# An AdaLN block on one core: new places for SyncE's transposing DMAs and for parts of GpSimd's, ScalarE's and TensorE's work

## What was changed

SyncE issues y's transposing DMA ahead of the read of m's rows (before, behind it), and x's moments and rows ahead of the result's store and of x1's transposing DMA (before, behind both). GpSimd does chunk 5's low part ahead of y's inverse deviation. ScalarE has another order in slot 1 and in slot 13, the one slot with output (O) and without attention (A), which `closing` names: there y's affine step of the slot before stands behind the first ReLU, and `z_high` behind the second. TensorE does `hidden` of 2 to 6, not 2 to 4, ahead of `attn_out` in slot 1.

```diff
--- before.py
+++ after.py
@@ -439,22 +439,22 @@
                     planes_to_memory(s + A)
                 if live(s, B):
                     statistics_out("m", s + B)
+                if live(s, A):
+                    planes_to_tokens(s + A)
                 if live(s, B):
                     statistics_in("m", s + B)
-                if live(s, A):
-                    planes_to_tokens(s + A)
                 if live(s, O):
                     x1_to_memory(s + O)
                 if live(s, A):
                     statistics_out("y", s + A)
                     statistics_in("y", s + A)
+                if live(s, S):
+                    statistics_out("x", s + S)
+                    statistics_in("x", s + S)
                 if live(s, E):
                     store(s + E, (p + E) % RING)
                 if live(s, O):
                     x1_to_tokens(s + O)
-                if live(s, S):
-                    statistics_out("x", s + S)
-                    statistics_in("x", s + S)
 
             first_slot()
             slots(sp, slot)
@@ -528,10 +528,10 @@
                     x1_upper_plane(s)
                 if live(s, 0):
                     low(s, 4)
+                if live(s, 0):
+                    low(s, 5)
                 if live(s, A):
                     inverse_std("y", s + A)
-                if live(s, 0):
-                    low(s, 5)
                 if live(s, 0) and not ends(s):
                     low(s, 6)
                 if live(s, S):
@@ -728,15 +728,16 @@
 
             def slot(s, p):
                 if s == 1:
-                    for k in range(2):
+                    for k in range(3):
                         hidden(s, k)
+                    hidden_relu(s, 3)
                     affine_y(s - 1)
-                    hidden_relu(s, 2)
-                    hidden_relu(s, 3)
+                    hidden_square(s, 3)
+                    hidden_relu(s, 4)
                     z_high(s)
-                    for k in range(2, 4):
-                        hidden_square(s, k)
-                        hidden_high(s, k)
+                    hidden_high(s, 3)
+                    hidden_square(s, 4)
+                    hidden_high(s, 4)
                 if ends(s):
                     hidden(s, 0)
                     hidden(s, 1, 2)
@@ -747,21 +748,29 @@
                         hidden_high(s, k - 1)
                     hidden_high(s, F - 1)
                     return
+                closing = live(s, O) and not live(s, A)
                 if live(s, 0) and s > 1:
                     hidden_relu(s, 0)
+                    if closing:
+                        affine_y(s - 1)
                     hidden_square(s, 0)
-                if live(s, A) and s > 1:
+                if closing:
+                    hidden_high(s, 0)
+                    hidden_relu(s, 1)
+                if live(s, O) and s > 1:
                     z_high(s)
-                if live(s, 0) and s > 1:
+                if closing:
+                    hidden_square(s, 1)
+                    hidden_high(s, 1)
+                    hidden(s, 2)
+                elif live(s, 0) and s > 1:
                     hidden_high(s, 0)
                     hidden(s, 1)
                     hidden(s, 2)
-                if live(s, O) and not live(s, A):
-                    z_high(s)
                 if live(s, A):
                     y_to_planes(s)
                 if live(s, 0):
-                    for k in range(4 if s == 1 else 3, 5):
+                    for k in range(5 if s == 1 else 3, 5):
                         hidden(s, k)
                 if live(s, A):
                     gating(s)
@@ -781,7 +790,7 @@
                 if live(s, B):
                     modulate_m(s, p)
                     m_high(s, p)
-                if live(s, A):
+                if live(s + 1, A):
                     affine_y(s)
 
             act.wait_ge(c_in, 16)
@@ -1328,7 +1337,7 @@
                     last_slot(s, p % 2)
                     return
                 q = p % 2
-                ahead = 5 if s == 1 else 3 if live(s, A) else 6
+                ahead = 7 if s == 1 else 3 if live(s, A) else 6
                 if live(s, 0):
                     hidden(s, q, 0)
                     hidden(s, q, 1)
```

## The computation

```python
mod = (silu(c) @ wmod).reshape(8, 6, 1, 256)          # shift, scale, gain of the two halves
sa, ca, ga, sb, cb, gb = (mod[:, i] for i in range(6))  # ga, gb held at least 0.25 from zero
h = layernorm(x) * (1 + ca) + sa
q, v = h @ Wq.T, h @ Wv.T
state = decay_scan(v, decay)                # state[t] = decay * state[t-1] + v[t], along a batch
y = layernorm(q * state) * ln_gamma + ln_beta
x = x + ga * ((y * silu(h @ Wg.T)) @ Wo.T)            # x1 below
h = layernorm(x) * (1 + cb) + sb                      # m below
drive = square(relu(h @ W_fc.T)) @ W_proj.T           # 256 -> 1024 -> 256
x = x + gb * spikes(drive) / 5                        # number of five thresholds that drive exceeds
```

## Where the time went without the edit

| what | value |
|---|---|
| time, median of 3 | 627.16 us |
| the profiled execution's own time | 633.99 us |
| span of its profile | 632.2 us |
| TensorE busy | 588.0 us (93%) |
| VectorE busy | 529.7 us (84%) |
| ScalarE busy | 423.0 us (67%) |
| GpSimd busy | 306.0 us (48%) |
| y's planes to memory, median from issue to landing | 2.8 us |
| y's transposing DMA, the same | 6.3 us |
| m's rows from memory, the same | 4.4 us |
| chain that ended last, largest part | y's transposing DMA, 12% |

### One profiled run, no edit

One profiled execution on the slowest core, in us unless ns is written; L12 is line 12 of the kernel. 1 busy time (PEld: TensorE's weight loads), 2 busy tenths in 40 slices (PEclk: granted clock), 3 DMA queues, 4 the chain that ended last, 5 costly groups with the idle time before them and its releaser, 6 DMA issues.

```text
span 632.2 us, 7235 instructions
## 1 busy us (share of the span) xinstructions
PE 588.0 (93%) x2465; PEld 456.6 (72%) x2465; DVE 529.7 (84%) x858; ACT 423.0 (67%) x577; POOL 306.0 (48%) x259
## 2 busy tenths in 40 slices
PE   8988999889989899999999899899999899889995
PEld 7866788667868686786868677686867678667774
DVE  4688879798899798899989898999989886767466
ACT  4444756666958586695858668585877848595760
POOL 2572636362637456263746536364754625362440
PEclk7989999899999999999999999999999989999999
DMA  9322153757564655647654665754464454412200
GB/s 348 135 84 101 34 201 96 206 120 214 133 165 154 150 166 125 208 135 176 172 128 171 146 176 134 222 144 110 179 168 136 110 133 135 100 55 79 68 33 33
DMA packets 91764, 88.21 MB, mean 140 GB/s; under 512 B 70096, under 2 KB 70096, under 8 KB 91472
## 3 DMA queue, kind: packets, MB, share of 16 engines
q1 hardware_dynamic: 91440, 86.96, 48.6%
q10 hardware_dynamic: 288, 0.79, 0.3%
HBM read 50.87 MB, written 22.72 MB: 116 GB/s over the span
## 4 chain that ended last, share of the span: by engine, by line
DVE 41%; DMA 21%; PE 18%; ACT 9%; POOL 7%; issue 4%; SPq 1%; DVEq 0%; POOLq 0%; ACTq 0%
DMA by_token<-y_planes 12%; PE drive L1241 7%; DMA stat_rows_m<-moments_m 5%; PE pair L1203 4%; DVE state L933 4%; DVE m L889 4%; DVE z_lo L979 4%; POOL by_token L493 4%; PE fc_ps L1203 3%; DVE h_lo L984 3%; DVE stats_y L868 3%; ACT m L662 3%; DVE spikes L925 3%; DVE m_lo L968 2%; DVE y L889 2%
## 5 line engine op out<-in xcount | busy, mean ns | idle before, releaser
L487 POOL TENSOR_TENSOR sq_lo<-hidden_f,sq_hi 128x512 fp32r<-128x512 f32 x111 | 162.7, 1478 | 155.5 <-ACT sq_hi L634 155.5
L1241 PE MATMUL drive<-sq_hi,proj_hi 128*128 128x512 f32 x256 | 105.2, 411 | 24.2 <-DVE sq_lo L989 12.9
L1203 PE MATMUL fc_ps<-m_hi,fc_hi 128*128 128x512 f32 x256 | 103.4, 404 | 6.1 <-ACT hidden_f L623 5.5
L1203 PE MATMUL fc_ps<-m_hi,fc_lo 128*128 128x512 f32 x256 | 102.1, 399 | 0.0
L1241 PE MATMUL drive<-sq_lo,proj_hi 128*128 128x512 f32 x256 | 102.1, 399 | 0.0
L1241 PE MATMUL drive<-sq_hi,proj_lo 128*128 128x512 f32 x256 | 102.0, 398 | 0.0
L623 ACT ACTIVATE hidden_f<-fc_ps 128x512 f32<-128x512 f32 x128 | 74.9, 586 | 39.3 <-PE fc_ps L1203 39.1
L1241 PEld LDWEIGHTS drive<-sq_hi,proj_hi 128*128 128x128 f32 x256 | 48.5, 190 | 48.3 <-POOL sq_lo L487 17.5
L634 ACT ACTIVATE sq_hi<-hidden_f 128x512 fp32r<-128x512 f32 x128 | 80.6, 631 | 3.8 <-DVE hidden_f L998 0.2
L1203 PE MATMUL fc_ps<-m_lo,fc_hi 128*128 128x512 f32 x256 | 82.4, 403 | 0.6
L630 ACT ACTIVATE hidden_f<-hidden_f 128x512 f32<-128x512 f32 x124 | 78.3, 632 | 3.8
(11 more groups left out here) (129 smaller groups left out, 1099.2 us busy)
## 6 DMA issues: line engine op xcount, KB each, us to landing
xt<-x_tok SPq DMA_DIRECT2D x16, 512.0 KB, 5.8
xc<-x_ch SPq DMA_DIRECT2D x16, 512.0 KB, 7.0
rows_m<-stat_rows_m SPq DMA_DIRECT2D x15, 512.0 KB, 4.4
out_ch<-x SPq DMA_DIRECT2D x15, 512.0 KB, 5.3
h<-x_ch SPq DMA_DIRECT2D x14, 512.0 KB, 6.2
rows_x<-stat_rows_x SPq DMA_DIRECT2D x14, 512.0 KB, 5.0
x_planes<-by_token SPq DMA_DIRECT2D x14, 512.0 KB, 3.2
y_planes<-by_token SPq DMA_DIRECT2D x13, 512.0 KB, 2.8
```

The costliest lines, as they stand in the source:

```text
L487: nc.gpsimd.tensor_tensor(sq_lo[:, k, :], sq[:, k % SQ, :], sq_hi[:, k, :].bitcast(F32), ALU.subtract).then_inc(sq_lo_ready, 1)
L1203: last = nc.tensor.matmul(out, w[:, columns:columns + P], x, start=i == 0, stop=i == n - 1)
L1241: last = nc.tensor.matmul(half(drive, j), w[:, k, j * P:(j + 1) * P], x[:, k, :], start=k == 0 and i == 0, stop=k == F - 1 and i == 2)
```

## Measured

The edit saved 4.0% of the run time.

With the change the kernel takes 602.51 us (median of 4 runs, 602.08 to 604.57) against 627.81 us before: a ratio of 0.9601, 95% interval [0.9565, 0.9637], or 25.3 us less. The profiled execution of before (633.99 us) was some 6 us above its median, so differences between the two traces (spans 632.2 and 601.1 us) come out 6 us larger than those between the medians.

The account below looks back on a forecast made before the run. VectorE was taken to pace the steady slots, with TensorE close behind. From 627.2 us, 12 us for y's DMA wait, 2 us for the closing slot and 1 us for slot 1 gave 612 us, 8 times in 10 between 603 and 621.

Parts of the forecast that it names:

- Main cause: Steady slots: VectorE's wait for y's transposing DMA, 22.1 us over 12 slots, mostly ends; 11 to 13 us gained.
- two reasons: y's transposing DMA leaves about 1.4 us earlier and no longer shares the engines with m's 512 KB broadcast just ahead.
- a term of the sum that was put at nothing: GpSimd does chunk 5's low part in idle time, so less of its work overlaps VectorE's h_lo; no size given.
- The floor: TensorE's own 34.5 us a slot keeps the time from going much further than 612 us.
- Slots 1 and 13: Closing slot: earlier z_hi ends most of VectorE's 4.0 us wait, DMA 2 us earlier: 2 us; slot 1: 1 us.
- x's rows ahead of the store and of x1's transposing DMA: Holds x1's transposing DMA back by about 3 us; its reader comes some 9 us after it lands, so costs nothing.
- The fear: x1's DMA, held back, delays m's statistics and x1 by 1 us or more a slot: 629 us; slower: 0.04.

## Looking back

### Why the time fell further than predicted

The prediction was 612 us with a range of 603 to 621 us, and 602.5 us was measured: the direction and the main mechanism were right, the size was too small. In this kernel the attention and feed-forward parts of 16 tiles overlap in slots; VectorE set the pace of each. It needs y with the tokens on the partitions, which a transposing DMA brings. SyncE issues that DMA, and also the 512 KB read of "m's rows", the moments of m as rows for all partitions. Every fp32 matrix is split in a high and a low part; making a low part is a subtract. GpSimd does it for most of the 8 chunks of the hidden layer, VectorE for h ("h_lo").

The main cause of the 25.3 us is the place of that DMA on SyncE, ahead of m's rows: 16.8 us when changed alone. The second is the place of GpSimd's low part of chunk 5: 9.5 us alone, 7.1 us on top of the first.

- **Main cause, right.** The forecast was that y's transposing DMA, issued ahead of m's rows, would no longer keep VectorE waiting for its statistics. With that edit alone the kernel took 611.5 us against 628.3 us, 16.8 us less, and the wait fell from 22.1 us to 2.1 us in the traces. The forecast had 11 to 13 us of ten steady slots' 13.7 us and a part of 2 us for the end, so this term was about 3 us short. The other 8.4 of the 22.1 us lay in the last two slots with this DMA, 2.5 us in slot 11 and 5.9 us in slot 12; the first became nothing and the second 2.1 us. Nine steady slots got 1.47 us shorter each, 13.2 us; the other 3.6 us of the 16.8 us lie outside them and were not divided further.

- **How it works, half right.** The forecast named two reasons: the DMA leaves 1.4 us earlier, and it no longer has m's 512 KB of rows just ahead of it. Only the second counts. With the new order, but with the DMA held until m's moments were in memory, it left 3.7 us after the write of the planes in the mean of nine slots, where it was 4.2 us before and 3.1 us with the early start. The kernel took 611.1 us, no more than with the early start. Two slots in which the DMA left after 4.35 and 4.60 us had no wait, while in the kernel before a slot in which it left after 3.42 us had one of 2.44 us. The DMA lands in 4.4 us when m's rows come behind it and in 6.3 us when they go ahead. The Trainium skill, page "DMA: Bandwidth & Descriptors", section "Two DMAs through the same engine are not ordered", says that within one queue of one DMA engine descriptors start in order, though they are pipelined. By that rule a transposing DMA behind 512 KB has to let it start first, and these traces agree, 6.3 against 4.4 us. The 1.9 us of difference are about what its issue on SyncE takes longer, 4.0 against 1.9 to 2.3 us in the medians, so they may lie in the issue; what happens there stays open.

- **The step that failed: a term of the sum that was put at nothing.** The forecast said in words that chunk 5's low part, done by GpSimd in idle time, would overlap less of VectorE's work, and gave it no microseconds. That edit alone took the kernel to 618.8 us, 9.5 us less. Before, two GpSimd subtracts ran back to back beside two subtracts of VectorE, h_lo and the first of m's rows; h_lo took 2.09 us where it takes 1.19 us alone, and the pair of m's 2.38 us where it takes 1.28 us. With one GpSimd subtract moved, one of the two collisions is gone, 9.6 us of VectorE's busy time over nine slots (300.3 to 290.7 us). A spare GpSimd subtract put into the place that was left brought the time to 634.7 us and the two operations from 30.4 us back to 41.0 us. TensorE waits for VectorE in either, 10.2 and 17.2 us. So it is the overlap, and not that TensorE gets the low parts earlier. The Trainium skill, page "SBUF — State Buffer", section "Who interferes with whom", says that a VectorE instruction with two SBUF inputs contends with a GpSimd instruction that reads SBUF, that the port pair they share is an exclusive lock, and that the order of issue decides which of the two is blocked. The trace agrees: the operations that grew have two SBUF inputs each, a GpSimd subtract that starts first takes 1.29 us, and h_lo, which started 0.29 us after one, grew by 0.9 us, about the 1.0 us that it had left.

- **The floor was put too high.** The forecast took TensorE's 34.5 us of busy time in a slot as what would stop the gain. But with the same matmuls the steady slots came out at 34.18 us, and TensorE is busy 34.04 us in one of 34.10 us, so the 34.5 us were not the least that they need. The two edits together took 604.3 us, 23.9 us less, where alone they make 26.3. These 2.4 us are inside the intervals of the three measurements, and they are no proof that TensorE stops the gain. In nine slots of the kernel after, 1.6 us are missing to the sum of what the two edits gave there alone, and VectorE's busy time is longer by as much (291.6 us against 290.0 us): the collision that is left falls on m's subtract, 1.1 us a slot, and no longer on h_lo, 0.9 us.

- **Slots 1 and 13, too much.** 1 us was counted for slot 1 and a part of 2 us for ScalarE's new order in slot 13. Without the new orders of ScalarE and TensorE the kernel took 603.4 us, with them 602.5 us, a difference inside the spread of the runs. In slot 13 VectorE's wait for ScalarE's high part of z did fall from 4.0 to 0.3 us, but TensorE's waits in the last 110 us of the span were 3.6 us without the new order and 3.5 us with it, and TensorE is the busier of the two there (62.2 of the last 71.1 us in the kernel after, VectorE 46.7 us). Between 85 and 160 us, slot 1 and its neighbours, TensorE waited 5.4 us without the new orders and 5.0 us with them: a wait of 2.4 us for a ReLU shrank to 0.7 us, and one of 0.2 us for VectorE's residual of the tile before grew to 3.0 us.

- **x's rows ahead of the store and of x1's transposing DMA, right.** The fear was that x1's DMA, held back, would delay m's statistics. It left 4.6 us later after the write of its planes, in the mean of nine slots, where about 3 us were expected, and it takes 7.2 instead of 6.6 us to land. Still, between 150 and 495 us VectorE waits for nothing but ScalarE's high part of m (14.8 us), as before, and once for that of h (0.6 us). With x's rows moved too the kernel took 603.4 us, without it 604.3 us: no cost and no gain that can be measured.

In sum, from 628.3 us the DMA's place takes the kernel to 611.5 us (16.8 us), chunk 5's place on top of it to 604.3 us (7.1 us; 9.5 us alone), and the rest of the change to 602.5 us (1.8 us, a step that the spread of the runs, 602.5 to 606.8 us for the former, nearly covers).

### What to carry to other kernels

When a transfer is waited for, look at what is issued ahead of it on the same queue before you try to start it sooner: a large transfer that is needed later belongs behind it. Compare the mean duration of the same operation at different places of the pacing engine: one that takes 2.09 us here and 1.19 us there may be held by a neighbour, which the lists of waits did not show here. Moving one small operation of an engine that has time to spare was worth 7 to 9.5 us here, about half of what the end of the wait was worth. And an engine's busy time in a slot that it does not pace is not a floor; count its instructions, or look for the shortest slot.

### What the runs showed of the hardware that was not expected

- The issue of a transposing DMA occupies SyncE for a time that depends on what was issued just ahead of it: 4.0 to 4.3 us in the medians of the three kernels that have it behind a 512 KB read, and 1.9 to 2.3 us in those of the five that have that read behind it. In the kernel after, x1's transposing DMA, which still follows the 512 KB store, takes 4.96 us in the median. No run takes the store away, so for x1's DMA the cause is not shown. The longer issue of y's holds everything behind it on SyncE, and its landing comes later by about as much (medians of 6.2 to 6.4 us instead of 4.4 to 4.5 us).
- m's rows, moved behind that DMA, paid little for it: 4.9 us to landing instead of 4.4 us.
- With a GpSimd subtract beside it VectorE's subtract of 128x1024 took 2.09 us in place of 1.19 us, and that of 128x512 twice took 2.38 in place of 1.28 us. One GpSimd operation too many (the spare subtract) also made collisions elsewhere in the slot, in the subtract of x's rows, 1452 instead of 1263 ns in the mean.
